# The layer boundary of a two-layer kernel, cut into units of 256 tokens and spread over the work on both sides

## The chip, the cores and the metric

The kernel runs on one core of a Trainium2 chip, in one launch. The metric is device time in microseconds (us). A core has a matrix engine (TensorE, PE in the profile; PEld is its loading of weights), VectorE (DVE), ScalarE (ACT), GpSimd (POOL) and SyncE (SP), which issues the transfers. Each works through its own list of instructions in order; they wait for one another through semaphores.

## The reference, cut to what matters

```python
h = layernorm(x) * (1 + ca) + sa;  x = x + ga * gated_linear_attention(h)      # layer 0
h = layernorm(x) * (1 + cb) + sb;  x = x + gb * (shared_expert(h) + top8_of_16_experts(h))
h = layernorm(x) * (1 + ca) + sa                                               # layer 1
q, k, v = h @ Wq, h @ Wk, h @ Wv                 # 8 heads of 64
q = softmax(q, over the 64) * 64 ** -0.5;  k = softmax(k, over the 256 tokens)
x = x + ga * ((q @ (k.T @ v)) @ Wo + bo)
h = layernorm(x) * (1 + cb) + sb;  x = x + gb * top2_of_8_experts(h)
```

`x` is 8 batches of 256 tokens with 128 features, in float32. `sa, ca, ga, sb, cb, gb` come from a small product per batch, of each layer apart.

## The kernel before, in words

Tokens lie on the 128 partitions: `X` holds 16 tiles of 128 tokens. A batch `b` is two tiles, a group `g` of the expert phase is four tiles (512 tokens, two batches). `HT` holds the normalised and modulated input, features on the partitions, as a high part and a low part (a float32 product is written as three fp32r products, `split_product`).

**Expert phase of layer 0.** 17 experts (number 0 is the shared one) run over four groups each. For every expert and group TensorE makes the gate and the up product (`expert_products`, banks `g % 2` and `2 + g % 2`), ScalarE the SiLU (`SIL`), VectorE the hidden value (`HB`, `hidden`), TensorE the down product (`expert_down`, banks 4 and 5, one group later), and VectorE adds it, weighted by the router, to `ACC` (`add_expert`). Experts run in order 0 to 16, and in each the groups 0 to 3; only the first two are in another order (`FIRST`). The weights of an expert are split into `FWH` (ScalarE, `high`) and `FWL` (GpSimd, `low`).

**Layer boundary.** When expert 16 is through: GpSimd multiplies `ACC` by the gate (`times_gate`), VectorE adds it to `X` (`combine`), takes mean and variance (`statistics`), GpSimd the power -0.5 (`deviations`), VectorE normalises into `XH` (`normed`), TensorE transposes, ScalarE scales and shifts into `H32` and the high part of `HT`, GpSimd subtracts for the low part (`group_low`). All of it goes group by group. Between the transposes TensorE does products that nobody reads (`keep_busy`). SyncE then loads the gates of layer 1 into `GB` (1 MB) and the first two batches of `HT` into `HTB`.

**Layer 1.** `run_batches` is a pipeline over batches: step `key = -1` only projects batch 0; step `key = b` finishes the attention of batch b (its *tail*) and projects batch b+1; from key 1 on it also normalises and routes batch b-1. Steps 3 to 6 are a loop of two. In a step TensorE does: transposes of `KE` (the exponentials of k), q products, transposes of `QN` (the normalised q), k products, `ctx` = k.T v, a v product, `m` = ctx times the output weights, a v product, `y`. What feeds them: VectorE `q_scores`, `q_sums`, the maxima `KM`, and `MS` (`m` scaled); ScalarE the exponentials and copies; GpSimd `QN`. The projections read `HTB`, a copy of the batch's `HT` by SyncE. Then a sparse expert phase over sorted rows ends the kernel. Every bank of PSUM has a counter for filled and one for emptied; the order of the uses is written out in tables (`batch_table`).

## Time and profile before

| | us |
|---|---|
| median of 3 runs (lowest, highest) | 711.26 (711.08, 713.73) |
| the profiled execution, its own time | 709.94 |
| its span in the trace | 708.1 |
| TensorE, VectorE, ScalarE, GpSimd busy | 656.4, 475.4, 358.9, 254.7 |
| last product of the expert phase starts to end | 474.72 |
| first product of layer 1 starts | 491.20 |
| steps 0, 1, 2, 3 of layer 1 start (first transpose of `KE`) | 498.08, 509.38, 521.26, 533.58 |

Times in the trace count from the start of the span; 1.84 us of the execution lie outside the span. Line numbers are those of the kernel before. In a row of a timeline the number in brackets is the engine's idle time in front of it and what ended that.

### The profile page before, as it was taken

Reading aid. Unit: us, or ns where it says so; the run is one execution under the profiler, and the core shown is the slowest. Engines: PE = TensorE matmul, PEld = TensorE weight load, DVE = VectorE, ACT = ScalarE, POOL = GpSimd, SP = SyncE. Lnnn points to the kernel's source line nnn. Section 1 sums busy time; section 2 is a strip of 40 time slices with the busy share of each in tenths; the row PEclk is TensorE's granted clock in tenths of the full one; section 3 lists DMA queues with packets and bytes.
Section 4 is the critical chain, followed back from the end, with each engine's and each line's share of the span. In section 5 each row is a group of like instructions: output and inputs, shape, how many; then the busy total and the mean of one; then the engine's idle time right before and its main releaser. Section 6 shows DMA issues by size and latency. Waiting matters only on the chain.

```text
span 708.1 us, 15056 instructions
## 1 busy us (share of the span) xinstructions
PE 656.4 (93%) x4773; PEld 552.0 (78%) x4773; DVE 475.4 (67%) x1395; ACT 358.9 (51%) x882; POOL 254.7 (36%) x381
## 2 busy tenths in 40 slices
PE   5789999999999999999999999998899998899990
PEld 4667778787877777787888888884789897599990
DVE  5555465656565555578777777788788886367764
ACT  3765565656565656555322322225676663156550
POOL 4222323232323232342200000036237776356560
PEclk9999999999999999999999999999999999999995
DMA  9155534353433343121000000002313400222225
GB/s 321 35 179 137 152 77 129 78 126 81 121 88 113 91 111 93 37 50 64 23 22 22 22 22 22 15 0 90 97 50 112 147 16 31 60 63 72 69 58 186
DMA packets 47196, 58.12 MB, mean 82 GB/s; under 512 B 3736, under 2 KB 41016, under 8 KB 44840
## 3 DMA queue, kind: packets, MB, share of 16 engines
q1 hardware_dynamic: 44872, 52.78, 26.2%
q0 software_dynamic: 2272, 4.69, 2.0%
q8 instruction: 28, 0.46, 0.3%
q14 instruction: 24, 0.20, 0.1%
HBM read 37.79 MB, written 15.47 MB: 75 GB/s over the span
## 4 chain that ended last, share of the span: by engine, by line
PE 69%; DVE 12%; ACT 9%; issue 5%; DMA 3%; POOL 2%; ACTq 0%; DVEq 0%; SPq 0%; POOLq 0%
PE bank L1740 66%; ACT DB L995 3%; ACT Q L966 1%; POOL expert_rows L842 1%; ACT SQ L1008 1%; DVE QM L1525 1%; DVE XH L1202 1%; DVE PB L1310 1%; PE bank L1908 1%; DMA OT<-wmod 1%; DMA HTB<-HT 1%; PE bank L2168 1%; DVE QE L1526 1%; DVE TMP L1335 1%; DVE ST L1189 1%
## 5 line engine op out<-in xcount | busy, mean ns | idle before, releaser
L1310 DVE TENSOR_TENSOR PB<-bank,DB 128x512 f32<-128x512 f32 x96 | 61.8, 685 | 75.3 <-PE bank L1740 71.7
L1740 PE MATMUL bank<-HTB,WAH 128*128 128x256 f32 x512 | 103.1, 297 | 5.4 <-ACT Q L966 3.9
L1740 PEld LDWEIGHTS bank<-HTB,WAH 128*128 128x128 f32 x512 | 79.1, 190 | 22.6 <-ACT Q L966 7.8
L1065 ACT ACTIVATE SIL<-bank 128x512 f32<-128x512 f32 x68 | 40.7, 598 | 104.7 <-PE bank L1740 104.7
L995 ACT ACTIVATE DB<-NR,NC 128x256 f32<-128x256 f32 (+1 forms) x256 | 93.3, 445 | 0.2 <-DVE PB L1310 0.2
L1740 PE MATMUL bank<-HT,FWH 128*128 128x512 f32 x272 | 90.9, 415 | 0.0
L1467 DVE SCALAR_TENSOR_TENSOR ACC<-bank,COMB,ACC 128x128 f32<-128x128 f32 x256 | 72.1, 344 | 12.0 <-PE bank L1740 8.5
L1740 PEld LDWEIGHTS bank<-FW,HB 128*128 128x128 f32 x544 | 70.9, 191 | 8.1 <-DVE HB L1479 1.9
L1740 PE MATMUL bank<-FW,HB 128*128 128x128 f32 x544 | 71.9, 275 | 1.5 <-DVE HB L1479 1.5
L1740 PE MATMUL bank<-HTB,WAL 128*128 128x256 f32 x256 | 72.2, 282 | 0.0
L708 POOL TENSOR_TENSOR FWL<-FW,FWH 128x256 fp32r<-128x256 f32 x17 | 12.5, 736 | 142.6 <-ACT FWH L960 142.6
L1479 DVE TENSOR_TENSOR HB<-SIL,bank 128x512 f32<-128x512 f32 x68 | 46.6, 686 | 19.2 <-ACT SIL L1065 15.3
L916 POOL DMA_INDIRECT result_rows<-YB,XB x39 | 42.8, 1098 | 38.0 <-DVE YB L1701 37.3
L1740 PE MATMUL bank<-Q,KG 64*128 64x128 f32 (+1 forms) x512 | 54.6, 343 | 0.7 <-ACT TO L966 0.7
L966 ACT ACTIVATE TO<-bank 128x512 f32<-128x512 f32 x32 | 19.1, 598 | 70.2 <-PE bank L1740 70.2
L1740 PE MATMUL bank<-HT,FWL 128*128 128x512 f32 x136 | 54.1, 398 | 0.0
L729 POOL TENSOR_TENSOR HS<-SQ 128x512 f32<-128x512 f32 x16 | 20.6, 1290 | 88.2 <-ACT SQ L1008 88.0
L1740 PE MATMUL bank<-PB,V 128*64 128x128 f32 (+1 forms) x512 | 52.2, 335 | 0.0
L1740 PEld LDWEIGHTS bank<-HT,FWH 128*128 128x128 f32 x272 | 46.3, 190 | 6.5
L1740 PEld LDWEIGHTS bank<-Q,KG 64*128 64x128 f32 x512 | 37.7, 186 | 16.6 <-issue 15.2
L1740 PEld LDWEIGHTS bank<-HTB,WAL 128*128 128x128 f32 x256 | 48.4, 189 | 0.0
L1177 ACT ACTIVATE HF<-bank,WS 128x128 f32<-128x128 f32 x124 | 35.5, 368 | 23.4 <-PE bank L1740 23.4
(239 smaller groups left out, 1394.6 us busy)
## 6 DMA issues: line engine op xcount, KB each, us to landing
NR<-decay_scratch SPq DMA_DIRECT2D x16, 1024.0 KB, 6.1
expert_rows<-FILL SPq DMA_DIRECT2D x16, 585.0 KB, 8.7
WALL<-w_ffn SPq DMA_DIRECT2D x8, 514.0 KB
HTB<-HT SPq DMA_DIRECT2D x16, 256.0 KB, 2.5
XB<-expert_rows SPq DMA_DIRECT2D x39, 65.0 KB, 1.9
FW<-w_ffn SPq DMA_DIRECT2D x17, 128.0 KB, 2.1
GB<-gate_scratch SPq DMA_DIRECT2D x2, 1024.0 KB, 5.1
YK<-result_rows SPq DMA_DIRECT2D x4, 512.0 KB, 5.2
```

The source lines that it names most:

```text
L708: nc.gpsimd.tensor_tensor(FWL[:, u, :], FW[:, u, 0:2, :].rearrange("p k n -> p (k n)"), FWH[:, u, :].bitcast(F32), ALU.subtract).then_inc( ...
L729: nc.gpsimd.tensor_tensor(HS[:, hh, :], SQ[:, 0, :], SQ[:, 1, :], ALU.add).then_inc(s_hsum, 1)
L842: nc.gpsimd.indirect_dma_start(expert_rows[:, :], bass.IndirectOffsetOnAxis(ap=SLOT[:, c, k, t:t + 1], axis=0), XD[:, c, k, t, :].bitcast( ...
L916: nc.gpsimd.indirect_dma_start(result_rows[:, :], bass.IndirectOffsetOnAxis(ap=XB[:, k, t, D + 1:D + 2].bitcast(U32), axis=0), YB[:, k, t, ...
L966: nc.scalar.activation(out_, bank[k][:, :], func, scale=scale).then_inc(emptied[k], 1)
L995: a = nc.scalar.activation(DB[:, par, e, wide * x_:wide * x_ + wide], NR[:, hh, h, at:S], ACT.Exp, scale=-1.0, bias=NC[:, c, bass.ds(b, 1) ...
L1065: nc.scalar.activation(SIL[:, k, :], bank[k][:, :], ACT.Silu).then_inc(emptied[k], 1)
L1177: a = nc.scalar.activation(HF[:, j % n, f, :], bank[k][:, BLOCK * h:BLOCK * h + BLOCK], ACT.Relu, bias=weights_of(j)[:, 2 * FT * P + f:2 * ...
L1310: nc.vector.tensor_tensor(PB[:, par, e, :], bank[first + e][:, :], DB[:, par, e, :], ALU.mult).then_inc(emptied[first + e], 1)
L1467: a = nc.vector.scalar_tensor_tensor(v, bank[k][:, D * t:D * t + D], COMB[:, GT * g + t, bass.ds(x, 1)], v, ALU.mult, ALU.add)
L1479: nc.vector.tensor_tensor(HB[:, k, :], SIL[:, k, :], bank[2 + k][:, :], ALU.mult).then_inc(emptied[2 + k], 1)
L1740: return nc.tensor.matmul(out_, lhsT, rhs, start=start, stop=stop, **kw)
```

## The change

The boundary is done in eight *units* of 256 tokens (a unit is a batch) with functions of their own (`unit_...`, `turn_unit`). The last two experts, 15 and 16, run their groups in the order `LAST`, so that groups 0 and 1 are through for both before groups 2 and 3. Units 0, 1 and 2 are prepared partly beside the last groups; the rest of the units is spread over steps -1 to 3 of layer 1. GpSimd now also adds to `X` (`unit_sum`). Step -1 makes k and v before q; step 0 makes its q products and k0 earlier. Steps -1 to 2 project from `HT` itself, and only batches 4 to 7 go through `HTB`. The products of `keep_busy` at the boundary are gone. The gates of layer 1 are loaded in two halves: the attention's half before `WLR` at the start of the expert phase, the other when all sums are done. An exponential of a constant stands behind the first unit on ScalarE. `QT` and `KT` change their places in the memory that `ACC`, `SIL` and `HB` leave.

```diff
+        LAST = ((15, 0), (15, 1), (16, 0), (16, 1), (15, 2), (15, 3), (16, 2), (16, 3))
         FIRST = ((0, 0), (0, 1), (0, 2), (1, 1), (1, 0), (0, 3), (1, 2), (1, 3))
...
                 return 2 - x
+            if isinstance(x, int) and x >= E0 - 1 and (x == E0) == (g < 2):
+                return E0 + 15 + g // 2
...
+            sp.dma_start(GB[:, 0, :, :].rearrange("p b d -> p (b d)"),
+                         gate_scratch[1, 0].rearrange("b d -> (b d)").partition_broadcast(P)).then_inc(s_gb, 16)
...
-            sp.wait_ge(x_done, B + NG)
-            sp.dma_start(flat_gb, gate_scratch[1].rearrange("a b d -> (a b d)").partition_broadcast(P)).then_inc(s_gb, 16)
...
-            load_htb(0, 0)
-            load_htb(1, 1)
+            sp.wait_ge(s_sum, B)
+            sp.dma_start(GB[:, 1, :, :].rearrange("p b d -> p (b d)"),
+                         gate_scratch[1, 1].rearrange("b d -> (b d)").partition_broadcast(P)).then_inc(s_gb, 16)
+
...
+                if key >= 3:
+                    sp.wait_ge(s_ht2, b + 4)
+                    load_htb(b + 3, v)
...
+            sp.wait_ge(s_ht2, 6)
+            load_htb(4, 0)
+            load_htb(5, 1)
...
-            def times_gate(g, ready, value):
-
...
-                    a = nc.gpsimd.tensor_tensor(v, v, gb, ALU.mult)
-                a.then_inc(s_gated, 1)
-            for g in range(NG):
-                times_gate(g, emptied[4 + g % 2], base2[4 + g % 2] + 2 * E0 + g // 2 + 1)
...
+            def unit_sum(c):
+
+                k, g = 4 + c // 2 % 2, c // 2
+                pool.wait_ge(emptied[k], base2[k] + (use(E0, g) + 1))
+                tiles = slice(TT * c, TT * c + TT)
+                link_pool(pool, nc.gpsimd.tensor_tensor(ACC[:, tiles, :], ACC[:, tiles, :],
+                                                        GB[:, 1, c, :].unsqueeze(1).to_broadcast([P, TT, D]), ALU.mult))
+                nc.gpsimd.tensor_tensor(X[:, tiles, :], X[:, tiles, :], ACC[:, tiles, :], ALU.add).then_inc(s_sum, 1)
...
+            def unit_deviations(c):
+
+                pool.wait_ge(s_var2, c + 1)
...
+                nc.gpsimd.tensor_tensor(r, r, MHALF[:, 0:TT], ALU.pow).then_inc(s_rstd2, 1)
...
+            def unit_low(c):
+
+                U, name = unit_bank(c)
+                pool.wait_ge(emptied[U.bank(name)], U.done(name))
+                nc.gpsimd.tensor_tensor(HT[:, 1, S * c:S * c + S], H32[:, c % 2, S:2 * S],
+                                        HT[:, 0, S * c:S * c + S].bitcast(F32), ALU.subtract).then_inc(s_ht2, 1)
...
+                if key == 2:
+                    unit_low(6)
+                if key == 3 and b == 3:
+                    unit_low(7)
...
+            unit_sum(0)
+            unit_sum(1)
+            unit_deviations(0)
+            unit_sum(2)
+            unit_deviations(1)
+            unit_low(0)
+            unit_sum(3)
+            unit_deviations(2)
+            unit_low(1)
+            unit_sum(4)
             batch(-1, U_p3[-1], 0, -1, 1, False, True, False)
+            unit_low(2)
+            unit_deviations(3)
+            unit_deviations(4)
+            for c in (5, 6, 7):
+                unit_sum(c)
             batch(0, U_p3[0], 0, 0, 0, True, True, False)
+            unit_low(3)
+            unit_low(4)
+            unit_deviations(5)
+            unit_deviations(6)
             batch(1, U_p3[1], 0, 1, 1, True, True, True)
+            unit_low(5)
+            unit_deviations(7)
             batch(2, U_p3[2], 0, 2, 0, True, True, True)
...
-            expert(E0, 0, 0, E0)
-            act_boundary(2)
+            expert(E0 - 2, 0, 16 * (E0 // 2), 1)
+            for n, (x, g) in enumerate(LAST):
+                gate_step(x, g)
+                if n == 0:
+                    high(E0, 0, 16 * (E0 // 2 + 1))
...
+            def unit_modulate(c):
+
+                U, name = unit_bank(c)
+                k = U.bank(name)
+                act.wait_ge(filled[k], U.done(name))
+                if c >= 2:
+                    act.wait_ge(s_ht2, c - 1)
+                for out_ in (H32[:, c % 2, S:2 * S], HT[:, 0, S * c:S * c + S]):
+                    a = nc.scalar.activation(out_, bank[k][:, 0:S], ACT.Identity,
+                                             scale=MODT[:, 1, 1, c:c + 1], bias=MODT[:, 1, 0, c:c + 1])
+                a.then_inc(emptied[k], 1)
+            unit_modulate(0)
+            nc.scalar.activation(EX[:, 0, :], EPS_T[:, :], ACT.Exp)
...
+                if key == 0:
+                    unit_modulate(2)
...
+                if key == -1:
+                    copy_out("v0", VV[:, v, 0, :])
+                    unit_modulate(1)
+                    copy_out("v1", VV[:, v, 1, :])
+                    key_exps()
...
+                if proj and tail:
+                    key_exps()
                     copy_out("v0", VV[:, v, 0, :])
...
+                if key == 0:
+                    unit_modulate(3)
+                    unit_modulate(4)
+                if key == 1:
+                    unit_modulate(5)
                 if norm:
...
-            def combine(g, gated, count):
...
-                v = X[:, GT * g:GT * g + GT, :]
-                nc.vector.tensor_tensor(v, v, ACC[:, GT * g:GT * g + GT, :], ALU.add).then_inc(x_done, 1)
...
-            with dve.Fori(0, (E0 - 2) // 2) as i:
+            with dve.Fori(0, E0 // 2 - 2) as i:
                 expert(2 * i + 2)
                 expert(2 * i + 3)
-            expert(E0)
-            add_expert(E0, NG - 1, base2, 1)
-            boundary(2, lambda g: combine(g, g + 1, B + g + 1))
+            expert(E0 - 2)
...
+            def unit_statistics(c):
+
+                dve.wait_ge(s_sum, c + 1)
...
+            def unit_normed(c):
+
+                dve.wait_ge(s_rstd2, c + 1)
...
+                    a = nc.vector.tensor_scalar(XH[:, c % 2, TT + t, :], X[:, n, :], MV[:, n, 0:1], RS[:, n:n + 1],
+                                                ALU.subtract, ALU.mult)
+                a.then_inc(s_xh2, 1)
+
+            for n, (x, g) in enumerate(LAST):
+                hidden(x, g, 2)
+                before = LAST[n - 1] if n else (E0 - 2, NG - 1)
+                add_expert(before[0], before[1], base2, 2)
+                if n == 4:
+                    unit_statistics(0)
+                if n == 5:
+                    unit_normed(0)
+                if n == 6:
+                    unit_statistics(1)
+            unit_normed(1)
+            unit_statistics(2)
+            add_expert(E0, NG - 1, base2, 2)
...
+                if key == 0:
+                    unit_statistics(3)
+                    unit_statistics(4)
...
+                if key == -1:
+                    unit_normed(2)
+                    for t in range(TT):
+                        q_scores(key, U, i, v, t)
+                if key == 0:
+                    unit_normed(3)
+                    unit_normed(4)
+                if key == 1:
+                    unit_normed(5)
+                if key == 2:
+                    unit_normed(7)
...
+                if key == 1:
+                    unit_normed(6)
...
+                if key == 0:
+                    unit_statistics(5)
+                    unit_statistics(6)
+                if key == 1:
+                    unit_statistics(7)
...
-                        if k == 2:
-                            keep_busy(U_p3[-1], 7, 2 if g else 7)
...
-            with pe.Fori(0, E0 // 2 - 1) as i:
+            with pe.Fori(0, E0 // 2 - 2) as i:
                 expert(2 * i + 2, 0, 16 * i + 32)
                 expert(2 * i + 3, 1, 16 * i + 32)
-            expert(E0, 0, 16 * (E0 // 2 + 1))
+            expert(E0 - 2, 0, 16 * (E0 // 2))
...
+            def turn_unit(c):
+
+                pe.wait_ge(s_xh2, c + 1)
...
+            for n, (x, g) in enumerate(LAST):
+                if n == 2:
+                    pe.wait_ge(s_fw_hi, E0 + 1)
+                    pe.wait_ge(s_fw_lo, E0 + 1)
+                expert_products(x, x % 2, g)
+                if n == 7:
+                    turn_unit(0)
+                if n == 1:
+                    pe.wait_ge(s_fwd[1], 16 * (E0 // 2))
+                if n == 3:
+                    pe.wait_ge(s_fwd[0], 16 * (E0 // 2 + 1))
+                before = LAST[n - 1] if n else (E0 - 2, NG - 1)
+                expert_down(before[0], before[0] % 2, before[1])
             expert_down(E0, 0, NG - 1)
...
-            boundary(2, None, 0)
...
+                h_ = HTB[:, v, :, :] if key >= 3 else HT[:, :, S * (key + 1):S * (key + 1) + S]
...
+                if proj and not tail:
+                    pe.wait_ge(s_ht2, 1)
+                    for name in ("k0", "k1", "v0"):
+                        project1(key, U, i, v, name)
+                    turn_unit(1)
+                    for name in ("v1", "q0", "q1"):
+                        project1(key, U, i, v, name)
+                    return
+                if key == 0:
+                    pe.wait_ge(s_ht2, 2)
+                    project1(key, U, i, v, "q0")
+                    project1(key, U, i, v, "q1")
+                    turn_unit(2)
...
-                if proj:
-
-                    loads = {-1: 5, 0: 5, 1: 6, 2: 6, 3: i + 7, 4: i + 7}[key]
-                    pe.wait_ge(s_htb[v], 16 * loads)
+                if key == 0:
+                    project1(key, U, i, v, "k0")
...
+                    if key >= 3:
+                        pe.wait_ge(s_htb[v], 16 * (i + 5))
+                    else:
+                        pe.wait_ge(s_ht2, b + 2)
...
+                if key == 0:
+                    turn_unit(3)
+                    turn_unit(4)
+                if key == 1:
+                    turn_unit(5)
...
+                if 1 <= key <= 2:
+                    turn_unit(key + 5)
```

On TensorE, from the last down products of the expert phase to the first product of layer 1 (`FW,HB` is a down product, `WLR,IDN` one of `keep_busy`, `IDN,XH` a transpose of the boundary, `WLH` a projection of layer 1), before:

```order
L1740 MATMUL bank<-FW,HB 128x128 x8
L1740 MATMUL bank<-WLR,IDN 128x512 x7
L1778 MATMUL bank<-IDN,XH 128x128 x4
L1740 MATMUL bank<-WLR,IDN 128x512 x2
...
L1778 MATMUL bank<-IDN,XH 128x128 x4
L1740 MATMUL bank<-WLH,HTB 128x512
L1740 MATMUL bank<-WLL,HTB 128x512
```

and now:

```order
L1849 MATMUL bank<-HT,FWH 128x512 x2
L1849 MATMUL bank<-HT,FWL 128x512
L2138 MATMUL bank<-IDN,XH 128x128 x2
L1849 MATMUL bank<-FW,HB 128x128 x8
L1849 MATMUL bank<-HT,WLH 128x256 x2
L1849 MATMUL bank<-HT,WLL 128x256
L1849 MATMUL bank<-HT,WLH 128x256 x2
L1849 MATMUL bank<-HT,WLL 128x256
L1849 MATMUL bank<-HT,WLH 128x256 x2
```

Sixteen transposes and the dummy products between the expert phase and layer 1 have become two transposes in front of the last eight down products; the first projections are those of k and read `HT`.

On GpSimd, from the multiplication by the gate on (`RS` is the power, `HT<-H,HT` the low part), before:

```order
L811 TENSOR_TENSOR ACC<-ACC,GB 128x256 x8
L694 TENSOR_SCALAR RS<-MV 128x4
L695 TENSOR_TENSOR RS<-RS,MHALF 128x4
L694 TENSOR_SCALAR RS<-MV 128x4
L695 TENSOR_TENSOR RS<-RS,MHALF 128x4
L694 TENSOR_SCALAR RS<-MV 128x4
L695 TENSOR_TENSOR RS<-RS,MHALF 128x4
L820 TENSOR_TENSOR HT<-H,HT 128x512
L694 TENSOR_SCALAR RS<-MV 128x4
L695 TENSOR_TENSOR RS<-RS,MHALF 128x4
L820 TENSOR_TENSOR HT<-H,HT 128x512 x3
```

and now:

```order
L820 TENSOR_TENSOR ACC<-ACC,GB 128x256
L822 TENSOR_TENSOR X<-X,ACC 128x256
L820 TENSOR_TENSOR ACC<-ACC,GB 128x256
L822 TENSOR_TENSOR X<-X,ACC 128x256
L828 TENSOR_TENSOR RS<-MV,EPS_T 128x2
L829 TENSOR_TENSOR RS<-RS,MHALF 128x2
L820 TENSOR_TENSOR ACC<-ACC,GB 128x256
L822 TENSOR_TENSOR X<-X,ACC 128x256
L828 TENSOR_TENSOR RS<-MV,EPS_T 128x2
L829 TENSOR_TENSOR RS<-RS,MHALF 128x2
L835 TENSOR_TENSOR HT<-H,HT 128x256
L820 TENSOR_TENSOR ACC<-ACC,GB 128x256
```

The sums now come two tiles at a time with the addition to `X` behind each; the low part of unit 0 stands behind the sums of units 1 and 2 and the deviation of unit 1.

On VectorE, from the last group but one of the experts on (`HB` is the hidden value, `ACC` the weighted addition, `ST` and `MV` the statistics), before:

```order
L1479 TENSOR_TENSOR HB<-SIL,bank 128x512
L1467 SCALAR_TENSOR_TENSOR ACC<-bank,COMB,ACC 128x128 x8
L1210 TENSOR_TENSOR X<-X,ACC 128x512
L1189 BN_STATS ST<-X 128x6 x4
L1192 BN_AGGR MV<-ST 128x2 x4
L1210 TENSOR_TENSOR X<-X,ACC 128x512
L1189 BN_STATS ST<-X 128x6 x4
L1192 BN_AGGR MV<-ST 128x2 x4
L1202 TENSOR_SCALAR XH<-X,MV,RS 128x128 x4
L1210 TENSOR_TENSOR X<-X,ACC 128x512
L1189 BN_STATS ST<-X 128x6 x4
```

and now, from the addition behind the last group but one on:

```order
L1520 SCALAR_TENSOR_TENSOR ACC<-bank,COMB,ACC 128x128 x4
L1574 BN_STATS ST<-X 128x6 x2
L1577 BN_AGGR MV<-ST 128x2 x2
L1532 TENSOR_TENSOR HB<-SIL,bank 128x512
L1520 SCALAR_TENSOR_TENSOR ACC<-bank,COMB,ACC 128x128 x4
L1588 TENSOR_SCALAR XH<-X,MV,RS 128x128 x2
L1574 BN_STATS ST<-X 128x6 x2
L1577 BN_AGGR MV<-ST 128x2 x2
L1520 SCALAR_TENSOR_TENSOR ACC<-bank,COMB,ACC 128x128 x4
L1756 MEMSET VAL 128x4x6
L1692 TENSOR_REDUCE KM<-bank 128x2
L1695 TENSOR_SCALAR KM<-KM 128x2
```

The additions to `X` are gone from VectorE, and statistics and norms of units 0 to 2 stand between the last hidden values and additions; the maxima `KM` of the first k come next.

## Rows read from the trace of the kernel before

**Rows 1.** Chain of waits, layer boundary: start us, us, what the chain ran through.

```profile
485.92 5.03 DMA HTB<-HT
```

**Rows 2.** Timeline of TensorE, 462 to 534 us: start us, us, engine, line, operation.

```profile
462.06 0.71 PE L1740 MATMUL bank<-HT,FWH 128*128 128x512 f32 x2
...
471.24 0.71 PE L1740 MATMUL bank<-HT,FWH 128*128 128x512 f32 x2
...
472.72 2.16 PE L1740 MATMUL bank<-FW,HB 128*128 128x128 f32 x16
474.72 6.17 PE L1740 MATMUL bank<-WLR,IDN 128*128 128x512 f32 x14
...
491.20 0.47 PE L1740 MATMUL bank<-WLH,HTB 128*128 128x512 f32 x1 [0.87 <-DMA HTB<-HT]
...
498.08 1.06 PE L2054 MATMUL bank<-IDN,KE 128*128 128x128 f32 x8 [1.95 <-ACT KE L1130]
...
521.01 0.42 PE L2140 MATMUL bank<-IDN,H 128*128 128x128 f32 x2
521.26 1.04 PE L2054 MATMUL bank<-IDN,KE 128*128 128x128 f32 x8
...
533.58 1.04 PE L2054 MATMUL bank<-IDN,KE 128*128 128x128 f32 x8
```

**Rows 3.** Timeline of VectorE, last groups of the experts.

```profile
466.94 1.13 DVE L1467 SCALAR_TENSOR_TENSOR ACC<-bank,COMB,ACC 128x128 f32<-128x128 f32 x4
...
470.69 0.69 DVE L1479 TENSOR_TENSOR HB<-SIL,bank 128x512 f32<-128x512 f32 x1 [0.33 <-ACT SIL L1065]
```

**Rows 4.** Timeline of GpSimd, boundary and layer 1; the first row from layer 0.

```profile
315.91 0.74 POOL L733 TENSOR_TENSOR SSQ<-BS 128x256 f32<-128x256 f32 x1
...
470.43 1.42 POOL L811 TENSOR_TENSOR ACC<-ACC,GB 128x256 f32<-128x256 f32 x2 [7.88 <-DVE ACC L1467]
...
508.35 2.04 POOL L878 TENSOR_TENSOR QN<-QE,QS 128x512 f32<-128x512 f32 x2 [8.79 <-DVE QS L1535]
...
514.93 0.70 POOL L745 TENSOR_TENSOR BRS<-BRS,MHALF 128x2 f32<-128x2 f32 x1
```

**Rows 5.** Timeline of VectorE, step 1 of layer 1.

```profile
511.15 0.69 DVE L1525 TENSOR_REDUCE QM<-bank 128x8 f32<-128x512 f32 x1
...
513.82 0.29 DVE L1351 BATCH_NORM_STATS2 BST<-X 128x6 f32<-128x128 f32 x1
...
514.50 0.66 DVE L1602 TENSOR_REDUCE KM<-bank 128x2 f32<-128x512 f32 x1
...
516.06 0.60 DVE L1361 TENSOR_SCALAR XH<-X,BMV,BRS 128x128 f32<-128x128 f32 x2
...
518.01 0.69 DVE L1618 TENSOR_TENSOR MS<-bank,RK 128x512 f32<-128x512 f32 x1 [1.06 <-PE bank L1740]
518.62 0.68 DVE L1534 TENSOR_REDUCE QS<-QE 128x8 f32<-128x512 f32 x1
```

**Rows 6.** Timeline of ScalarE, boundary and step -1.

```profile
481.99 0.56 ACT L936 ACTIVATE H<-bank,MODT 128x256 f32<-128x256 f32 x1 [9.17 <-PE bank L1778]
...
493.67 1.28 ACT L1114 ACT_TABLE_LOAD   x1 [1.37 <-DVE QE L1526]
```

**Rows 7.** Timeline of VectorE, first group boundary of layer 0.

```profile
16.62 3.02 DVE L1202 TENSOR_SCALAR XH<-X,MV,RS 128x128 f32<-128x128 f32 x4
```

**Rows 8.** Timeline of GpSimd, the same stretch.

```profile
16.34 2.44 POOL L701 TENSOR_TENSOR WAL<-Q,WAH 128x1024 fp32r<-128x1024 f32 x1 [0.19 <-ACT WAH L948]
```

**Rows 9.** Timeline of SyncE's queue, start of the expert phase.

```profile
321.37 0.33 SPq L609 DMA_DIRECT2D WLR<-w_l  x1
```

**Rows 10.** Timeline of ScalarE, start of the expert phase.

```profile
333.38 1.48 ACT L1086 ACTIVATE WLH<-WLR 128x1536 fp32r<-128x1536 f32 x1
```

**Rows 11.** Page, DMA issues: transfer, count, size of one, median us to landing.

```profile
GB<-gate_scratch SPq DMA_DIRECT2D x2, 1024.0 KB, 5.1
```

**Rows 12.** Page, granted TensorE clock in 40 slices of the span, tenths of full speed.

```profile
PEclk9999999999999999999999999999999999999995
```

More of the change, by code:

```diff
@@ L1204, in normed, with boundary @@
                 a.then_inc(s_xh, 1)
-            def combine(g, gated, count):
-                dve.wait_ge(s_gated, gated)
-                v = X[:, GT * g:GT * g + GT, :]
-                nc.vector.tensor_tensor(v, v, ACC[:, GT * g:GT * g + GT, :], ALU.add).then_inc(x_done, 1)
-                dve.wait_ge(x_done, count)
-            def boundary(k, before, take=None, between=None):
-                U = U_b[k]
-                before(0)
-                statistics(k, 0)
+            def boundary():
+                for g in range(2):
+                    dve.wait_ge(s_x[g], 16)
+                    statistics(g)
@@ L1218, in boundary @@
                 for g in range(NG + 2):
-                    if g + 1 < NG and (k or g == 0):
-                        before(g + 1)
-                        statistics(k, g + 1)
                     if g < NG:
-                        normed(k, g)
-                    if k == 0 and g == 1:
+                        normed(g)
+                    if g == 1:
                         for q in (2, 3):
-                            before(q)
-                            statistics(k, q)
-                    if g == 0 and between is not None:
-                        between()
@@ L1231, in boundary @@
-                    if k == 0 and 1 <= g <= NG:
+                            dve.wait_ge(s_x[q], 16)
+                            statistics(q)
+                    if g == 0:
+                        take_modulation()
+                    if 1 <= g <= NG:
                         q = g - 1
-                        tr = U.bank(("tr", q))
-                        dve.wait_ge(emptied[tr], U.done(("tr", q)))
+                        tr = U_0.bank(("tr", q))
+                        dve.wait_ge(emptied[tr], U_0.done(("tr", q)))
@@ L1235, in boundary @@
                         nc.vector.tensor_tensor(HT[:, 1, GW * q:GW * q + GW], H32[:, q % 2, :],
                                                 HT[:, 0, GW * q:GW * q + GW].bitcast(F32), ALU.subtract).then_inc(s_ht, 1)
-                    if take is not None and g >= 2:
+                    if g >= 2:
                         q = g - 2
-                        rt = U.bank(("rt", q))
-                        dve.wait_ge(filled[rt], U.done(("rt", q)))
-                        take(slice(GT * q, GT * q + GT), bank[rt]).then_inc(emptied[rt], 1)
@@ L1242, in boundary @@
-                if take is not None:
-                    for q in (NG - 2, NG - 1):
-                        dve.wait_ge(emptied[U.bank(("rt", q))], U.done(("rt", q)))
+                        rt = U_0.bank(("rt", q))
+                        dve.wait_ge(filled[rt], U_0.done(("rt", q)))
+                        take_decay(slice(GT * q, GT * q + GT), bank[rt]).then_inc(emptied[rt], 1)
+                for q in (NG - 2, NG - 1):
+                    dve.wait_ge(emptied[U_0.bank(("rt", q))], U_0.done(("rt", q)))
@@ L1725, in _ @@
                 weigh_rows(j)
+            dve.wait_ge(s_gb, 48)
             for g in range(NG):
@@ L1779, in boundary @@
                         a.then_inc(filled[b_], 1)
-                    if g and weights is not None:
+                    if g:
                         q = g - 1
-                        tr = U.bank(("tr", q))
-                        pe.wait_ge(emptied[tr], U.done(("tr", q)))
-                        b_ = open_bank(U, ("rt", q))
+                        tr = U_0.bank(("tr", q))
+                        pe.wait_ge(emptied[tr], U_0.done(("tr", q)))
+                        b_ = open_bank(U_0, ("rt", q))
                         for t in range(GT):
```

162 lines of the change are left out of this document (83 added, 79 removed).

## Prediction

> **What bounds the kernel now.** I read the chain of waits first, then the timelines around the one place where it leaves TensorE for long. TensorE ends the expert phase at 474.72 and starts the first product of layer 1 at 491.20 [rows 2]: 16.48 us in which it does only products that nobody reads and the transposes of the boundary. The chain runs there through VectorE, GpSimd and at last through a transfer of 5.03 us [rows 1]. Behind it TensorE paces again: steps 0, 2 and 3 of layer 1 start at 498.08, 521.26 and 533.58, thus 23.18 us for two and 12.32 for the third [rows 2]; step -1 takes 6.88 and has a wait of 1.95 in it, for the exponentials of k. In the expert phase a group takes (471.24 - 462.06) / 4 = 2.295 us [rows 2], and VectorE waits 0.33 us in each for a SiLU [rows 3]. So the question is when the first product of layer 1 can start, and what of the boundary's work is late for the steps -1 to 2.
>
> **Start of layer 1.** The last eight groups start at 471.24 - 7 x 2.295 = 455.2 and then every 2.295. Now (16, 0) is the third of them. The addition of a group starts 2.58 us after the products of the next group do (464.36, four groups' pitch after 455.2, to 466.94 [rows 2, 3]) and takes 1.13, so (16, 0) is in `ACC` at 462.06 + 2.58 + 1.13 = 465.8. GpSimd then sums units 0 and 1: a product of 0.71 (1.42 for two), an addition that no row shows, taken as 0.74 like the same size in layer 0 [rows 4], and some 0.1 for the link, 1.55 a unit: 467.4 and 468.9. VectorE's statistics of a unit take 0.68 (513.82 to 514.50), a norm 0.60 [rows 5]. Unit 0: statistics 468.0 to 468.7 behind the addition of (16, 1); deviation on GpSimd about 1.0 (0.70 for the power [rows 4], the rest for addition and link) to 469.9; norm behind the addition of (15, 2) to 470.9. TensorE reaches its two transposes behind the last group's products, at 472.72 [rows 2], so all this is hidden beside groups. Two transposes cost 0.25 (521.01 to 521.26 [rows 2]); ScalarE needs two modulations of 0.56, pipelined to 1.0 [rows 6], to 474.15. GpSimd meanwhile does sum 2 and the deviation of unit 1, whose statistics end at 473.2, so it is free at 474.3; the low part takes 0.74, to 475.0. TensorE's own queue is through at 474.72 + 0.25 + about 0.1 for a late hidden value = 475.1. First product at 475.1 in place of 491.20: **-16.1**. What goes with it at no cost: the transfers of `HTB` (steps -1 to 2 read `HT` in place), the additions to `X` on VectorE, the table load of 1.28 before the first exponential [rows 6], which now stands behind unit 0 where ScalarE waits.
>
> **Steps -1 to 2 get the rest.** TensorE: seven pairs of transposes more, 7 x 0.25 = **+1.75**. Its waits: the 1.95 for the exponentials goes, because k comes first. In its place step 0 waits for `QN`: the last addition (16, 3) on VectorE ends at about 477.3, the maxima of k take 1.56 (514.50 to 516.06), the norm of unit 2 0.60, two `q_scores` 2.67 (511.15 to 513.82), two sums with their reciprocals 1.65 (0.68 each [rows 5], the rest an estimate), the last `QN` 1.04 [rows 4]: 484.9. TensorE has by then done step -1 (to 479.6), two q products, unit 2, the transposes of `KE` and k0, to 482.9. It waits some 2.2 us: **0** against the 1.95 and the small waits of step -1 before. GpSimd does sums 5 to 7 (4.65 us) after the deviations 3 and 4, to about 493.6; `QN` of batch 1 stands behind them and is wanted by TensorE at about 495.7: just in time, 0, and 1.55 if one sum more stood there.
>
> **VectorE is late.** It gets six statistics (0.68) and six norms (0.60) in these steps, 7.7 us; it has 1.06 us to spare in step 1 before `MS` [rows 5]. TensorE waits for its norms where it turns units 3 and 4 (step 0) and unit 5 (step 1), and for `MS`. Unhindered I walk these to a few tenths each, about the small waits that they fill: 0. But VectorE and GpSimd get in each other's way: a `TENSOR_SCALAR` row of four norms took 3.02 us [rows 7] while GpSimd ran a subtraction of 2.44 from 0.28 us before it [rows 8]; two norms take 0.60 elsewhere [rows 5], so four take about 1.1, and 1.9 us was lost: the rest of the GpSimd instruction. GpSimd will be busy about three quarters of this stretch, with instructions of 0.7 to 1.04. Half of one, three quarters of the time, is 0.3 a norm; four norms (of units 3 or 4, 5, batch 0's and 7's) are waited for: **+1.15**. The bounds: 0, if GpSimd is between instructions; 9 norms x 1.04 = 9.4, if each of the nine loses a whole `QN`. I take the value near the row, since its loss was the remainder of one instruction. Less than nothing is excluded, since a collision only delays.
>
> The Trainium skill has a rule here: GPSIMD Engine Reference, section 8 (Key points), says that GpSimd shares its SBUF interfaces with VectorE and contends with VectorE instructions that work in a two-port mode or have two SBUF inputs. By it every norm beside GpSimd pays, which is the bound of 9.4; the row agrees that one did.
>
> **Edits at nothing.** The half of the `GB` load now goes ahead of `WLR`, which was issued at 321.37 [rows 9] and cast at 333.38 [rows 10]. A whole load of `GB` took 5.1 us to land [rows 11]; half of it, and `WLR` of 768 KB at that pace 3.8, fit into the 12.0 us with over 5 to spare. Without this cover ScalarE would hold the SiLUs and each us would count. The order of the experts costs nothing if expert 16's weights are split in time: its cast stands behind the first SiLU (done at about 457.3), its low part ends by 458.1, wanted at 455.2 + 4.59 = 459.8. The second half of `GB` is wanted only at the end.
>
> **Sum.** -16.1 + 1.75 + 0 + 1.15 = **-13.2** from the profiled execution's 709.94: 696.7. That execution was 1.3 under the median; the same step from 711.26 gives **698.1**.
>
> **Rivals.**
> *The clock falls.* The dummy products are gone and step 0 has a wait of 2.2 us on TensorE. The granted clock is full in every slice but the last, where TensorE has nothing more to do and it is at 5 tenths, 1.2 of 2.4 GHz [rows 12]. Against: the wait of 1.95 before 498.08 and the thin stretch before it left it at full speed. Price: at 1.2 GHz each us of matrix work takes one more. From the wait at 483 to the end of step 2 there are some 35 us of work; if 13.2 of them run low, the gain is eaten, and above that the kernel is **slower**; with all of it low 733.
> The Trainium skill, TensorE: Matmul & The Clock Gate, Part 4 (PE-mode transpose), says that transposes do not count as busy work for that clock; each step holds sixteen or more of them, and did so before at full speed, so the trace speaks against it here.
>
> *VectorE becomes the bound.* Collisions at their upper end, 9.4 in place of 1.15: 711.26 - 4.95 = **706.3**. For: GpSimd's new load; against: it waits itself in between, and most VectorE work in these steps reads PSUM.
>
> *The first unit is a group late.* Its chain crosses engines seven times; the low part stands behind the statistics of unit 1, and those behind two additions. If it slips by a group, 2.3 us: **700.4**. For: three engines with no slack over it; against: 1.8 us of slack up to the transposes (470.9 to 472.72).
>
> *It doesn't do what it says:* the units are ready early, but what they save is given back in the loop, which another engine would have to pace. The steps are 12.3 long in TensorE's work and VectorE waits in them, so I see no such engine: 711.
>
> **How the numbers follow.** Forecast 0.66; a group late 0.13; VectorE the bound 0.13; no change 0.04; clock 0.04. Faster means by more than 0.5% (3.6 us), about what a measurement of this kernel can tell from no change: the first three cases, 0.92; same 0.04; slower 0.04. The forecast's own range is 695.5 to 700.5: collisions 0 to 3, waits for transposes that fill old gaps. The range for 8 in 10 takes in the late group and half of the VectorE case: 694.5 to 703.5.
>
> **What would show it.** Right: the first product of layer 1 within 1 us of 475.1 and no idle TensorE between phases; a wait of about 2.2 us before the first transposes of `QN`; step 1 starting some 15 us earlier than before, steps 2 and 3 some 14 and 13.2, and the same distance to the end behind. Wrong: norms of 0.6 to 1.6 us in rows of two with TensorE waiting for `XH` or `MS` (VectorE's case); the first k product waiting for `HT` on GpSimd beyond 477 (late group); matmul rows of double length (clock); a SiLU waiting at 333 for `WLR`, or products at 460 waiting for `FWL`.

## The result and the profile after

The changed kernel takes **700.29 us** (median of 4 runs, 700.06 to 700.71) against 712.33 for the kernel before beside it (711.08 to 713.73): a ratio of 0.985, 95% interval 0.983 to 0.987. The forecast was 698.1 with a range of 694.5 to 703.5. The profiled execution took 700.11 with a span of 698.4 and a granted clock of 0.983.

TensorE's timeline of the changed kernel, with the rows that answer to [rows 2]; the brackets give the wait before a row and what ended it:

```profile
471.50 0.71 PE L1849 MATMUL bank<-HT,FWH 128*128 128x512 f32 x2
...
472.98 0.38 PE L2138 MATMUL bank<-IDN,XH 128*128 128x128 f32 x2
...
474.72 1.16 PE L1849 MATMUL bank<-FW,HB 128*128 128x128 f32 x8 [0.47 <-DVE HB L1532]
476.10 0.47 PE L1849 MATMUL bank<-HT,WLH 128*128 128x256 f32 x2 [0.22 <-POOL HT L835]
...
482.58 1.04 PE L2198 MATMUL bank<-IDN,KE 128*128 128x128 f32 x8
...
486.54 1.09 PE L2216 MATMUL bank<-IDN,QN 128*128 128x128 f32 x8 [2.21 <-POOL QN L891]
...
488.68 3.04 PE L1849 MATMUL bank<-KT,VV 128*128 128x128 f32 x16
...
494.98 2.05 PE L1849 MATMUL bank<-MS,QT 128*128 128x128 f32 x16
496.87 1.04 PE L2198 MATMUL bank<-IDN,KE 128*128 128x128 f32 x8
...
505.32 1.16 PE L1849 MATMUL bank<-WO,CT 128*128 128x128 f32 x8 [1.24 <-ACT CT L1189]
...
510.66 1.04 PE L2198 MATMUL bank<-IDN,KE 128*128 128x128 f32 x8
...
518.48 1.16 PE L1849 MATMUL bank<-WO,CT 128*128 128x128 f32 x8 [0.60 <-ACT CT L1189]
```

The first product of layer 1 starts at 476.10 instead of 491.20, 15.1 us earlier. Of that, 12.5 is left at the start of step 1 (496.87; before, 509.38), 10.6 at step 2 and 10.0 at step 3 (523.62). From there on the distance stays within 0.4. So the boundary gave nearly what was forecast, and steps -1 to 2 took back 5.1 us: 47.52 us from the first product to step 3, before 42.38. Two odd places can be seen: behind the wait of 2.21 the context products take 3.04 instead of 1.95, and in step 1 the products with `CT` wait 1.24 for ScalarE. Both look like the cause. Neither is by itself.

The chain of waits of the same kernel shows what is; these are some of its longest pieces between 478 and 510:

```profile
478.31 0.62 DVE KM L1692
479.13 0.60 DVE KM L1692
479.84 1.05 DVE XH L1588 x2
480.89 0.61 DVE QM L1612
...
489.87 0.60 DVE KM L1692
491.06 2.51 DVE XH L1588 x4
493.69 0.52 DVE RK L1715
494.24 0.70 DVE MS L1719
494.98 2.07 PE bank L1849 x16
497.07 0.43 DVE YT L1736
...
506.61 0.69 DVE MS L1719
507.30 0.60 DVE QS L1621
508.12 0.56 DVE QS L1621
508.83 1.50 DVE XH L1588 x2
```

It hardly leaves VectorE between 474 and 516: one visit to TensorE of 2.07 us, for the y products that wait for `MS`. The busy time of each engine in steps 0 (from 484) and 1, and in the slow stretch (columns: TensorE products, weight loads, VectorE, ScalarE, GpSimd, then the granted clock), says the same; the first line is step 1 of the kernel before:

```profile
509.38:521.26 11.88, 11.73 (x90) 10.51 (x89) 9.73 (x27) 7.45 (x19) 3.55 (x6) 1.00 0.28 79
...
484.00:496.87 12.87, 10.37 (x67) 9.22 (x67) 12.13 (x31) 9.39 (x25) 9.85 (x15) 0.87 0.07 16
496.87:510.66 13.79, 12.24 (x94) 11.00 (x93) 13.13 (x39) 9.17 (x24) 7.87 (x13) 1.00 0.47 151
...
486.50:491.50 5.00, 4.96 (x31) 4.96 (x31) 4.83 (x16) 2.20 (x4) 3.43 (x7) 0.66 0.00 0
```

VectorE is busy for 13.13 of step 1's 13.79 us; before, for 9.73 of 11.88. Over steps -1 to 2 together its busy time rises from 32.96 us (of 42.38) to 45.22 (of 47.52). The granted clock in the slow stretch is a mean of its two levels: 0.50, thus 1.2 GHz, from 487.6 to 490.8, full speed around it. VectorE's own timeline shows what a norm takes with GpSimd busy beside it (first and third row) and with GpSimd idle (second):

```profile
470.53 1.26 DVE L1588 TENSOR_SCALAR XH<-X,MV,RS 128x128 f32<-128x128 f32 x2
...
505.17 0.60 DVE L1588 TENSOR_SCALAR XH<-X,MV,RS 128x128 f32<-128x128 f32 x2
...
508.83 1.50 DVE L1588 TENSOR_SCALAR XH<-X,MV,RS 128x128 f32<-128x128 f32 x2
```

And GpSimd's timeline shows why the first product is 1.0 late: the low part of unit 0 stands behind the deviation of unit 1, which waits for VectorE's statistics.

```profile
474.17 0.19 POOL L828 TENSOR_TENSOR RS<-MV,EPS_T 128x2 f32<-128x2 f32 x1 [2.47 <-DVE MV L1577]
474.45 0.70 POOL L829 TENSOR_TENSOR RS<-RS,MHALF 128x2 f32<-128x2 f32 x1
475.12 0.72 POOL L835 TENSOR_TENSOR HT<-H,HT 128x256 fp32r<-128x256 f32 x1
```

### The profile page after: what moved, and what is told of

Read it like the earlier page. It is cut to its first block, busy times and chain, and to the rows that moved or that the text cites. A ratio compares the mean times of both kernels' runs of the same rounds, so it can differ in the third digit from the quotient of the medians.

```text
span 698.4 us, 14965 instructions
## 1 busy us (share of the span) xinstructions
PE 646.4 (93%) x4747; PEld 549.3 (79%) x4747; DVE 476.9 (68%) x1391; ACT 358.4 (51%) x883; POOL 262.6 (38%) x401
## 4 chain that ended last, share of the span: by engine, by line
PE 66%; DVE 15%; ACT 8%; issue 5%; DMA 2%; POOL 1%; ACTq 0%; DVEq 0%; SPq 0%; POOLq 0%
PE bank L1849 65%; ACT DB L1026 3%; DVE QM L1612 1%; ACT Q L997 1%; DVE QE L1613 1%; DVE XH L1588 1%; POOL expert_rows L851 1%; ACT SQ L1039 1%; DVE PB L1363 1%; DMA OT<-wmod 1%; PE bank L2014 1%; DVE XH L1266 1%; PE bank L2324 1%; DVE TMP L1388 1%; DVE ACC L1520 1%
```

## The experiments

Theory A: TensorE sets the end of step 0 (its wait and the slow stretch behind it). Theory B: VectorE's list does, in steps 0 to 2. Theory C: ScalarE's list does in step 1, by the exponentials that stand ahead of `CT`. Traces differ by up to 1.9 us in when layer 0 ends, so the starts below count from the start of the last eight down products of layer 0 (474.72 in the changed kernel), in us of the profiled execution; the ratio is to the kernel before, measured beside each. The changed kernel and "both" were not measured beside each other.

| kernel | y of step 0 | step 1 | step 2 | step 3 | median us | ratio (95%) |
|---|---|---|---|---|---|---|
| changed | 20.26 | 22.15 | 35.94 | 48.90 | 700.29 | 0.985 (0.983-0.987) |
| changed again | 20.34 | 22.23 | 36.04 | 49.03 | 700.45 | 0.985 (0.982-0.987) |
| k1 early | 20.25 | 23.60 | 36.90 | 49.88 | 701.26 | 0.987 (0.985-0.989) |
| sums early | 19.94 | 21.73 | 35.50 | 48.50 | 699.94 | 0.986 (0.984-0.987) |
| both | 18.04 | 19.93 | 33.72 | 46.71 | 698.20 | 0.983 (0.982-0.985) |
| both again | 18.10 | 19.99 | 33.78 | 46.77 | 698.17 | 0.983 (0.981-0.985) |
| statistics late | 20.33 | 22.22 | 36.04 | 49.03 | 701.24 | 0.988 (0.986-0.990) |
| filler | 20.34 | 22.23 | 36.03 | 49.02 | 700.42 | 0.985 (0.982-0.987) |
| norms on ScalarE | 17.67 | 20.10 | 34.08 | 46.77 | 697.57 | 0.981 (0.979-0.984) |
| the same, later | 17.66 | 20.09 | 33.83 | 46.38 | 696.80 | 0.980 (0.979-0.982) |
| unit 6 later | 18.11 | 20.00 | 32.42 | 47.22 | 698.55 | 0.983 (0.981-0.985) |

**k1 early.** In TensorE's step 0:

```diff
             if key == 0:
                 project1(key, U, i, v, "k0")
+                project1(key, U, i, v, "k1")
...
-                if proj:
-                    if key:
-                        project1(key, U, i, v, "k0")
+                if proj and key:
+                    project1(key, U, i, v, "k0")
                     project1(key, U, i, v, "k1")
```

> The changed kernel with one edit: in step 0 the k1 products (0.96 us at the full clock, 1.29 us measured at the half clock) stand before the wait for QN instead of behind it. Theory A (TensorE bounds step 0: the 2.21 us wait and the half clock behind it): the wait of 2.21 us shrinks to two of under 1 us, k1 leaves the stretch behind it and the context products run in 1.95 us instead of 3.04, so the y products of step 0 start about 2.4 us before 494.98 and the time falls from 700.3 to 697.9 to 698.6. Theory B (VectorE bounds step 0: it has no idle time between 477 and 496, and the y products start when MS ends at 494.93): the context and m products are 2.4 us earlier and wait, MS stays within 0.4 of 494.24, the time stays 700.3 +- 0.4.

Its timeline of TensorE, at the end of step 0:

```profile
491.88 0.44 PE L2138 MATMUL bank<-IDN,XH 128*128 128x128 f32 x2 [0.68 <-DVE XH L1588]
...
493.37 0.44 PE L2138 MATMUL bank<-IDN,XH 128*128 128x128 f32 x2 [1.05 <-DVE XH L1588]
...
494.72 3.52 PE L1849 MATMUL bank<-MS,QT 128*128 128x128 f32 x16 [0.22 <-DVE MS L1719]
```

TensorE got 2.3 us ahead and waits for VectorE instead, for `XH` and for `MS`; the y products start at 20.25, where they did. A is out. B's time, 700.3 +- 0.4, was missed as well: the median is 701.26 (699.78 to 702.93). The profiled execution was the slowest of the four. In it the y products ran at half speed (3.52 for 2.05; 0.50 granted from 494.5 to 497.7) behind those waits, and step 1 starts 1.4 later, step 3 1.0 later. Here the low clock did cost time.

**Sums early.** GpSimd's list:

```diff
             unit_deviations(2)
+            unit_sum(4)
             unit_low(1)
-            unit_sum(4)
+            unit_sum(5)
+            unit_sum(6)
             batch(-1, U_p3[-1], 0, -1, 1, False, True, False)
             unit_low(2)
+            unit_sum(7)
             unit_deviations(3)
             unit_deviations(4)
-            for c in (5, 6, 7):
-                unit_sum(c)
```

> The changed kernel with one edit: GpSimd's sums of units 4 to 6 stand ahead of QN of batch 0 (in its idle time 478.4 to 484.4) and that of unit 7 right behind the low part of unit 2, instead of sums 5 to 7 at 490.40 to 494.99 beside VectorE's norms of units 3 and 4. Both theories: the four norms take 1.1 to 1.2 us instead of 2.51, the negation of the second k maxima and that of RK 0.17 instead of 0.66 and 0.51. Theory A (TensorE bounds step 0): nothing is earlier but MS by up to 0.6, the time stays 700.3 +- 0.4. Theory B (VectorE bounds step 0): MS runs as soon as the m products end (493.6 instead of 494.24), the y products 0.65 earlier, and the same in every later step; time 699.2 to 699.7. If the two norms of a pair still take over 0.9 us with no GpSimd operation beside them, contention is not what lengthens them.

VectorE's timeline, units 3 and 4:

```profile
491.23 1.12 DVE L1589 TENSOR_SCALAR XH<-X,MV,RS 128x128 f32<-128x128 f32 x4
...
494.31 0.69 DVE L1720 TENSOR_TENSOR MS<-bank,RK 128x512 f32<-128x512 f32 x1 [1.66 <-PE bank L1850]
```

The four norms fall from 2.51 to 1.12 with no GpSimd sum beside them, so contention lengthened them. VectorE now waits 1.66 for TensorE's products; the y products come 0.3 earlier (B said 0.65). The median lies within what can be told from no change, so the time alone does not tell A from B. In this execution the clock fell behind the 2.21 too (0.50 granted from 487 to 490), and the waiting for TensorE's products means that here it may have held `MS` up.

**Both.** 

> Both edits together (k1 ahead of the QN wait, GpSimd's sums early). Theory A: as k1_early, 697.9 to 698.6. Theory B (the two paths, TensorE's to the m products and VectorE's to MS, are within 0.7 us of each other, so each edit alone is covered by the other path): the y products of step 0 start about 2.0 us before 494.98, the time is 697.8 to 698.6, while k1_early alone gives 700.3 and sums_early alone 699.5. So it is the difference between this run and the two single ones that tells A from B: under B the two gains do not add, they only come together.

The y products come 2.2 us earlier, and the time is 698.20:

```profile
492.50 2.05 PE L1850 MATMUL bank<-MS,QT 128*128 128x128 f32 x16
```

Each edit alone gave 0.0 and 0.3, both 2.2: two paths of nearly one length, as B says. The clock stayed full here from 484 to 492, so part of the 2.2 may be the low stretch that TensorE's path no longer has; these runs don't split that. Measured once more, beside two kernels that build on it:

> The kernel with both edits (k1 ahead of the QN wait, GpSimd's sums early) once more, as the yardstick of the two beside it: 697.8 to 698.8, steps 1 and 2 of 13.79 and 13.0 us.

It took 698.17, with step 1 of 13.79 and step 2 of 12.99.

**Statistics late.** On VectorE, the statistics of units 5 and 6 move from the end of step 0's list to behind step 1's two `q_scores`:

```diff
-                if key == 0:
-                    unit_statistics(5)
-                    unit_statistics(6)
...
+                if key == 1:
+                    unit_statistics(5)
+                    unit_statistics(6)
                 if norm:
                     batch_statistics(3, b - 1, v)
```

> The changed kernel with one edit: the statistics of units 5 and 6 (498.96 to 500.28 on VectorE) stand behind the two q scores of step 1 instead of ahead of them. The q scores, ScalarE's exps, the QT copies and CT come 1.3 us earlier in both theories, so the m products' wait for CT (1.24 us) goes. Theory C (the way through ScalarE's list to CT bounds step 1): the y products of step 1 start 1.2 us before 507.46, time 699.0 to 699.3. Theory B (VectorE's list bounds step 1 too): MS stays at 506.6 since the same work stands ahead of it, the wait only moves from the m products to the y products, time 700.3 +- 0.3.

TensorE's timeline:

```profile
487.09 1.09 PE L2216 MATMUL bank<-IDN,QN 128*128 128x128 f32 x8 [2.21 <-POOL QN L891]
...
488.73 1.95 PE L1849 MATMUL bank<-KT,VV 128*128 128x128 f32 x16
...
504.78 1.16 PE L1849 MATMUL bank<-WO,CT 128*128 128x128 f32 x8 [0.15 <-ACT CT L1189]
...
506.40 0.44 PE L2138 MATMUL bank<-IDN,XH 128*128 128x128 f32 x2 [0.46 <-DVE XH L1588]
...
507.92 2.05 PE L1849 MATMUL bank<-MS,QT 128*128 128x128 f32 x16
```

The wait for `CT` falls from 1.24 to 0.15, and step 1 still takes 13.82 us. C is out; the same VectorE work stands ahead of `MS`, which starts 31.99 us behind the last down products, where it was 31.89. The median, 701.24, is 0.6 above the upper end of B's time. Step 3 starts at 49.03, as in the changed kernel's second execution, so that time is not lost in the steps that the edit touches; what it is stays open. By chance this execution also kept the full clock behind its wait of 2.21 (context products 1.95), and its y products start at 20.33 all the same: the slow stretch cost the changed kernel nothing.

**Filler and the change again.** Four unread products of 128x256 ahead of the wait for `QN` in step 0:

```diff
                 if tail:
+                    if key == 0:
+                        k = open_bank(U, (key, "qT0"), i)
+                        for _ in range(4):
+                            mm(bank[k][:, 0:S], IDN[:, :], WLR[:, 0, 0:S], True, True)
                     pe.wait_ge(s_qn, 2 * b + 2)
```

> The changed kernel with four unread products of 128x256 (0.4 us each at the full clock) on TensorE ahead of the QN wait of step 0, which leaves some 0.5 us of the 2.21. If the idle time is what lowers the clock, the granted clock is 1.0 from there to the end of step 0, k1 takes 0.96 and the context products 1.95. Theory B (VectorE sets the end of step 0): the y products start as far behind the last down products of layer 0 as without it (20.26 us), the time is that of the changed kernel within 0.4. Theory A (the half clock costs the step 1.7 us): 698.4 to 698.8.

> The changed kernel itself once more, as the yardstick of the runs beside it. 700.0 to 700.8. Whether TensorE runs at half speed behind the 2.21 us wait for QN is open: in two of the three kernels that kept this wait it did, in one it did not. If VectorE sets the end of step 0, the y products start 20.2 to 20.3 us after the last down products of layer 0 either way; if TensorE sets it, they start 1.7 us earlier where the clock stays up.

TensorE's timeline with the filler:

```profile
486.38 1.09 PE L2220 MATMUL bank<-IDN,QN 128*128 128x128 f32 x8 [0.48 <-POOL QN L891]
488.03 1.95 PE L1849 MATMUL bank<-KT,VV 128*128 128x128 f32 x16
```

The clock stays full (1.00 granted from 484 to 492), and time and y products are those of the changed kernel beside it, 700.42 and 700.45. In that second run of the changed kernel the clock fell again behind the 2.21 (0.52 granted from 486.3 to 489.6).

**Natural order.** One part undone, with the work on units 0 and 1 as much later in the lists of VectorE and TensorE:

```diff
-        LAST = ((15, 0), (15, 1), (16, 0), (16, 1), (15, 2), (15, 3), (16, 2), (16, 3))
+        LAST = ((15, 0), (15, 1), (15, 2), (15, 3), (16, 0), (16, 1), (16, 2), (16, 3))
```

> The changed kernel with one part undone: the last two experts' groups in their natural order, expert 15 groups 0 to 3, then expert 16 groups 0 to 3, so that unit 0 gets its last sum two groups of 2.30 us later (its statistics two places later in VectorE's list, its transposes behind the last expert products). If the order of the groups is what brings the early start: the first product of layer 1 comes 3.5 to 4.6 us later against the last down products (1.38 us behind them in the changed kernel), the time is 703.5 to 705. If the units alone bring it (VectorE has 7 norms to do after it anyhow and bounds steps 0 to 2): less than 1.5 us is lost, 700.3 to 701.8.

TensorE's timeline of it; its down products stand behind the turn of unit 0, so it is compared from the start of the last group's products, 471.14 here and 471.50 in the changed kernel:

```profile
476.07 0.69 PE L2135 MATMUL bank<-IDN,XH 128*128 128x128 f32 x2 [2.39 <-DVE XH L1586]
476.55 1.91 PE L1846 MATMUL bank<-FW,HB 128*128 128x128 f32 x8
478.87 0.77 PE L1846 MATMUL bank<-HT,WLH 128*128 128x256 f32 x2 [0.41 <-POOL HT L833]
```

704.92 us (ratio 0.991, 0.988 to 0.994), 4.5 more than the changed kernel beside it. The first product comes 7.73 us behind the last group's start instead of 4.60, 3.1 later (a little under what was expected), and step 3 4.3 later; behind the wait of 2.39 the granted clock is 0.50 to 0.54 until 483. VectorE then waits 1.81 us for the slow down products and 1.33 for the first q products, so part of the loss is that low clock. So the order of the groups, with the clock that goes with it, is worth 4.5 of the 11 to 12 us; the rest comes from the other parts of the change, which this run doesn't split.

**Norms on ScalarE.** On top of both edits, units 3 to 7:

```diff
+            def act_normed(c):
...
+                    a = nc.scalar.activation(XH[:, c % 2, TT + t, :], X[:, n, :], ACT.Identity,
+                                             scale=RS[:, n:n + 1], bias=NB[:, n:n + 1])
```

> Both edits of before (k1 ahead of the QN wait, GpSimd's sums early), and the normalisations of units 3 to 7 taken from VectorE and done on ScalarE (two Identity activations of 128x128 each, with a bias that GpSimd works out in two small operations), units 3 and 4 turned behind the y products of step 0. Theory B (VectorE's list bounds steps 0 to 2): VectorE loses 1.1 us in step 0, 0.6 + 1.5 in step 1 and 0.6 to 1.0 in step 2; step 0's y products start 0.5 earlier than with the two edits alone, step 1 falls from 13.79 to 12.2 to 12.6, step 2 from 12.96 to 12.4 to 12.7; time 695.3 to 696.5. Rival (ScalarE's list is as full: 9.2 of 13.8 us busy in step 1 but in order behind the exps): m waits for CT as long as before, time 698.2 +- 0.5 or more.

TensorE's timeline, end of step 1:

```profile
506.54 0.58 PE L1869 MATMUL bank<-M,H 128*128 128x8 f32 x4 [1.48 <-ACT H L1061]
```

VectorE now waits in step 1 (0.54 for the products ahead of `MS`), but the step takes 13.98: TensorE waits 1.48 for a modulation that stands behind a norm in ScalarE's list. Step 3 starts at 46.77, as with both edits alone. B's time (695.3 to 696.5) was missed, and 697.57 lies just under the rival's 698.2 +- 0.5. The rival was right that ScalarE's list is as full, but not about the place: the wait for `CT` fell to 0.28, and the wait for `H` took over. Moving units 6 and 7 behind that modulation:

> The kernel with the norms of units 3 to 7 on ScalarE, with the one of unit 6 (0.89 us) and that of unit 7 moved behind the modulation and the v1 copy in ScalarE's list. There TensorE waited 1.48 us at the end of step 1 for the modulated H of batch 0, which stood in ScalarE's list behind the norm of unit 6. If ScalarE's list has become the bound of step 1 in place of VectorE's: this wait falls to 0.5 to 0.7, step 1 from 13.98 to 13.0 to 13.3, the time by 0.5 to 0.9 to 696.3 to 697.1. If something else holds step 1, it stays 13.9 to 14.0.

The wait for `H` fell to 0.72, near what was expected, but a wait of 0.30 for the later norm came, and step 1 only fell to 13.74, between the two forecasts; what holds it there is open. 696.80 us (696.57 to 698.93) is the best median of these kernels. It is 1.4 under "both again", which was measured beside it, and 3.6 under the changed kernel's 700.45, which was not.

**Unit 6 later.** On top of both edits, VectorE's statistics of unit 6 behind the q sums of step 1, its norm, turn and low part a step later.

> The same, with VectorE's work on unit 6 taken out of the stretch of step 1 that stands ahead of MS: its statistics (0.65 us) stand behind the q sums of step 1, its norm (1.50 us beside QN) in step 2 with that of unit 7, its turn and its low part a step later. Theory B (VectorE's list up to MS sets step 1): the m products wait 0.6 less for CT, MS and the y products come 0.65 earlier, the wait of 0.30 for XH goes; step 1 falls to 12.6 to 13.1, step 2 stays 12.9 to 13.4 (a norm and a turn more); time 0.4 to 1.0 below the kernel without this edit. If not VectorE but a wait elsewhere sets step 1, it stays 13.8.

Step 1 falls to 12.42 us, better than B's 12.6 to 13.1. Step 2 rises to 14.80, which was not expected; its waits in TensorE's timeline:

```profile
514.96 1.16 PE L1850 MATMUL bank<-WO,CT 128*128 128x128 f32 x8 [1.06 <-ACT CT L1189]
...
521.02 0.63 PE L2139 MATMUL bank<-IDN,XH 128*128 128x128 f32 x4 [0.84 <-ACT XD L1213]
```

VectorE is busy 14.12 of the 14.80. The work was moved, not hidden: 698.55, no gain, where B said 0.4 to 1.0. But it is the run that shows best that VectorE's list sets step 1: with one unit's work less in it, the step is 1.4 shorter.

## Why the prediction was right, and where not

- **Start of layer 1, -16.1.** Measured -15.1. The chain was the one described. It was late by 0.26 before its first step (the group starts at 471.50) and by 0.66 from the norm of unit 0 (1.26 for 0.60, beside GpSimd's sum). That norm held up the statistics of unit 1, for which GpSimd waited ahead of the low part. This one collision counted fully, and the forecast had none there. The rival of a late group (2.3 us) did not come.
- **Seven transposes, +1.75.** Start to start they take 0.14 + 0.22 + 0.35 + 0.22 + 0.28 + 0.21 = 1.42.
- **Waits, 0.** The wait for `QN` was forecast at 2.2 and took 2.21, but both its ends came about 1.5 later than walked (TensorE ready at 484.33 for 482.9, `QN` turned from 486.54 for 484.9), so the exact match is luck; the wait of 1.95 for the exponentials is gone. GpSimd's sums ended at 494.99, later than the 493.6, and `QN` of batch 1 was in time, as said.
- **VectorE, "Unhindered I walk these to a few tenths each" and +1.15: this is the term that failed.** Steps -1 to 2 grew by 5.1, of which 1.4 are transposes: 3.7 stand against 1.15.

  The size was near: units 1 to 7 lost 3.15 on their norms, 0.45 each on average, against 0.3 (two norms took 1.01, 1.05 and 1.50 in place of 0.60, four took 2.51 in place of 1.12; units 5 and 7 lost nothing). The counting was not: the forecast charged only the four norms that TensorE waits for (and 4 x 0.3 is 1.2, not 1.15), and took the moved work itself, 7.7 us by its own count, as free. Short operations lost up to half a us each besides.

  VectorE's busy time in these steps rose by 12.3 us, and its idle time before was 9.4 in all; from step -1 to step 1 hardly any was left, so whatever lengthened its list, awaited or not, came out at `QN`, `CT` or `MS`. The 1.06 that it had to spare in step 1 [rows 5] was less than one unit's statistics and norm (1.28), and the step got more than that. How much of the 3.7 is collisions and how much the moved work, no run shows: taking 1.4 of collisions away alone gave 0.3.

  The rival "VectorE becomes the bound", with its chance of 0.13, is what happened, at a third of the price given to it; the last rival, that the loop gives the gain back, came true for a third of the gain (5.1 of 15.1). TensorE was expected to show it by waiting for `XH` or `MS`. It waited for `XH` only once, 0.31 us; its longer waits were for `QN` and `CT`, which hang on the same list. The forecast's own sign for this stretch did not come: steps 1, 2 and 3 were to start some 15, 14 and 13.2 us earlier and started 12.5, 10.6 and 10.0 earlier.
- **The rule on shared ports.** The Trainium skill, GPSIMD Engine Reference, section 8 (Key points), says that VectorE instructions in a two-port mode or with two SBUF inputs contend with GpSimd. If the norms are such instructions, they pay by it beside GpSimd, and those out of its way are free. The runs agree: 2.51 against 1.12, and the scores from PSUM ran at 0.68 beside GpSimd's sums.
- **The clock.** This rival was given 0.04 as it would have cost the gain. The clock did fall behind the 2.21, for 3.4 us, and cost nothing, because the y products wait for VectorE anyway (20.3 with and without it). That is luck: the prediction had priced each slow us of TensorE as lost, as it was in k1 early. "The wait of 1.95 left it at full speed" was weak evidence for a wait of 2.2. Its reading that sixteen transposes in each step at full speed speak against the rule it quotes is too strong: they stand there among other products.
- **Edits at nothing.** Right: the cast of the layer 1 weights stands at 333.64, all of that phase being 0.26 later, no SiLU waits for it, and TensorE waits nowhere between 345 and 474.
- **The sum.** -13.2 was forecast on the profiled execution, -9.8 came (709.94 to 700.11). Of the 3.4 between them, the start is 1.0 and VectorE 2.6, and the cheaper transposes give 0.3 back. The median forecast missed by 2.2 only: the kernel before had run 1.3 above its profiled time in the median and the changed one only 0.2, which is luck. The two edits together bring the time to 698.2, by chance the forecast's number: they take away the largest collision and fill the wait for `QN`.

## What to carry to other kernels

When a boundary is dissolved into the next stage, add the moved work to each engine's list in that stage and compare with its idle time there; once an engine is full, all of its work is on the path, not only what another engine visibly waits for. A wait or a slow stretch on the busiest-looking engine proves nothing by itself: take it away, and if the end of the step doesn't move, look for the second path of the same length. Two edits that give 0.0 and 0.3 us alone can give 2.2 together.

## What the hardware showed that was not expected

- TensorE's granted clock behind a wait: of four executions with the wait of 2.21 us for `QN`, it fell in three (changed, changed again, sums early: 0.50, thus 1.2 GHz, for 3 to 3.5 us) and stayed full in one (statistics late). It fell after 2.39 (natural order: 0.50 to 0.54 until 483) and stayed full after 1.95 (the kernel before) and 1.62 (natural order, for `QN`). In k1 early it fell after several short waits (0.83, 0.40, 0.68, 1.05 within 10 us); with the filler it stayed full after 0.48 and 1.05. Where it falls is not settled by these runs.
- VectorE's statistics (two in 0.47), which read SBUF only, kept their time beside GpSimd's additions of 0.74, while a negation of 128x2 took 0.66 for 0.17.
